# The seventh product of a batch in the first product's bank, and the last small store from ScalarE's queue

**Profile.** How to read it: one execution, slowest core, us unless ns; L and a number is a source line. 1 busy time by engine, 2 the same in 40 slices (tenths; PEclk the granted TensorE clock), 3 DMA queues, 4 the chain that set the end, 5 groups by cost and what they waited for, 6 DMA issues and landing times.

```text
span 346.0 us, 5143 instructions
## 1 busy us (share of the span) xinstructions
PE 341.4 (99%) x1896; PEld 310.8 (90%) x1896; DVE 215.7 (62%) x561; ACT 100.3 (29%) x230; POOL 96.3 (28%) x101
## 2 busy tenths in 40 slices
PE   8999999999999999999999999999999999999995
PEld 7999999999999998899899899889889889989984
DVE  4997889875954296738447555654654753834722
ACT  5663122032233231413413323322421331341110
POOL 3002603623957470500500500320140050050000
PEclk9999999999999999999999999999999999999999
DMA  8952685462170596260150033034034026012002
GB/s 243 289 201 85 208 304 199 162 273 80 61 224 3 203 417 259 74 196 0 61 170 40 33 123 114 21 105 147 1 116 154 0 72 198 1 61 89 0 31 92
DMA packets 20733, 44.21 MB, mean 128 GB/s; under 512 B 4579, under 2 KB 12003, under 8 KB 20452
## 3 DMA queue, kind: packets, MB, share of 16 engines
q1 hardware_dynamic: 20418, 43.75, 36.0%
q10 hardware_dynamic: 290, 0.14, 0.2%
HBM read 27.54 MB, written 16.64 MB: 128 GB/s over the span
## 4 chain that ended last, share of the span: by engine, by line
PE 93%; DMA 3%; DVE 3%; ACT 0%; issue 0%; DVEq 0%; SPq 0%
PE ps L1066 37%; PE ps L987 26%; PE ps L1019 12%; PE ps L978 7%; PE ps L1047 6%; DMA x_raw<-xT 3%; PE ps L1031 3%; PE ps L959 1%; DVE s L251 1%; DVE x L251 1%; PE ps L1043 0%; PE ps L996 0%; PE ps L1028 0%; DVE o_sb L895 0%; ACT x L248 0%
## 5 line engine op out<-in xcount | busy, mean ns | idle before, releaser
L987 PE MATMUL ps<-wf_hl,wc_hl 128*128 128x456 f32 (+1 forms) x504 | 89.4, 339 | 0.0
L987 PEld LDWEIGHTS ps<-wf_hl,wc_hl 128*128 128x128 f32 x504 | 82.7, 188 | 6.4
L1019 PE MATMUL ps<-g,x 128*128 128x264 f32 x384 | 49.8, 285 | 0.0
L1019 PEld LDWEIGHTS ps<-g,x 128*128 128x128 f32 x384 | 48.7, 188 | 0.7
L1066 PE MATMUL ps<-back,s 128*128 128x456 f32 x192 | 45.1, 370 | 0.0
L1066 PEld LDWEIGHTS ps<-back,s 128*128 128x128 f32 x192 | 35.5, 188 | 4.2
L708 DVE SCALAR_TENSOR_TENSOR bsum<-wf_hl,bc,bsum 128x456 f32<-128x456 f32 (+1 forms) x48 | 35.7, 788 | 0.5 <-DVE tmp L784 0.2
L1066 PE MATMUL ps<-back,x 128*128 128x456 f32 x144 | 33.8, 370 | 0.0
L472 POOL TENSOR_TENSOR x_raw<-x_raw 128x512 f32<-128x512 f32 x8 | 10.3, 1290 | 77.4 <-DVE x L251 77.4
L248 ACT ACTIVATE s<-x_raw 128x512 fp32r<-128x512 f32 x32 | 19.2, 628 | 41.8 <-POOL x_raw L476 21.0
L1066 PEld LDWEIGHTS ps<-back,x 128*128 128x128 f32 x144 | 26.6, 188 | 2.5
(11 more groups left out here) (102 smaller groups left out, 443.9 us busy)
## 6 DMA issues: line engine op xcount, KB each, us to landing
x_raw<-xT SPq DMA_DIRECT2D x8, 1024.0 KB, 5.4
back<-t_dram SPq DMA_DIRECT2D x7, 912.0 KB, 8.5
t_dram<-stg SPq DMA_DIRECT2D x2, 2280.0 KB, 7.6
out<-o_sb SPq DMA_DIRECT2D x16, 256.0 KB, 2.1
out<-o_sb SPq DMA_DIRECT2D x16, 228.0 KB, 2.0
wc_raw<-wc SPq DMA_DIRECT2D x6, 512.0 KB, 3.5
wf_raw<-wf SPq DMA_DIRECT2D x5, 580.0 KB, 4.7
t_dram<-stg SPq DMA_DIRECT2D x2, 912.0 KB, 4.4
```

Source lines behind the costliest of these rows:

```text
L987: ins = pe.matmul(block_sums(q, b), wc_hl[q % 2][:, a, k * P:(k + 1) * P], wf_moving[b][:, m, k, :], start=(k == 0 and n == 0), stop=(k == ...
L1019: ins = pe.matmul(ps[CONV_BANK[h]][:, 0:CW], x[:, 2 * h + i % 2, a, i // 2, :], g[:, m, i, :], start=(i == 0 and n == 0), stop=False, skip ...
```

**Timings so far.**

- time, median of 3 runs: 348.23 us (348.02 to 348.3)
- profiled execution: 347.82 us, span 346.0 us
- TensorE matmul busy: 341.4 us, 99% of the span
- VectorE / ScalarE / GpSimd busy: 62% / 29% / 28%
- chain that ended last: PE 93%, DMA 3%, DVE 3%
- granted TensorE clock: 1.000
- TensorE's waits for VectorE's line 943: 2.6 us in all, 8 times, seen at the weight load of line 1031
- small store of 28 KB, last two of the kernel: median 1.8 us from issue to landing
- large store of 228 KB beside it, last two: median 2.0 us from issue to landing

**Computes.**

```python
def _L0_cond_ref(x, weight, bias, lora_a, lora_b, scaling, adapter_id):
    base = einsum('bsi,oi->bso', x, weight) + bias
    low = einsum('bsi,bri->bsr', x, lora_a[adapter_id])
    return base + scaling[adapter_id][:, None, None] * einsum('bsr,bor->bso', low, lora_b[adapter_id])

def _L0_ffn_ref(x, gate_w, base_w, base_b, lora_A, lora_B):
    weights, selected = top_k(einsum('bsd,ed->bse', x, gate_w), 2)
    weights = softmax(weights)
    w_full = sum(one_hot(selected, 8) * weights[..., None], axis=2)
    low = einsum('bsd,erd->ebsr', x, lora_A)
    lora_out = einsum('ebsr,eor,bse->bso', low, lora_B, w_full)
    return einsum('bsd,od->bso', x, base_w) + base_b + 2.0 * lora_out

x = x + _L0_ffn_ref(_L0_cond_ref(x, ..., itok), ...)
```

**Change tried.** The stack product, the seventh product P3 and the expert products of the block c12 are summed in bank A, which P1 and P2 used before, in place of bank C, where P5, the sixth, lies. VectorE gets one more addition per batch: it adds P5 from bank C to U2 in `c12`. The semaphores follow: P3's part waits for VectorE's last reading of bank A in this batch, the next P1 for the writing of c12, the next P5 for the new addition. In the last batch the store of 56 columns behind c12 is issued by ScalarE.

```diff
@@ sync
-            store_c12(B - 1)
+            sp.wait_ge(s_c12, B)
+            sp.dma_start(out[2 * B - 2, :, OUT0 + HALF:D], o_sb[:, 0, n2]).then_inc(s_st12, 16)
@@ scalar, at its end
+            act.wait_ge(s_c12, B)
+            store_side(act, TPB * B - TPB, s_st12)
@@ vector
             def write_c12(b):
-                dve.wait_ge(s_u2, b + 1)
+                dve.wait_ge(s_u2p5, b + 1)
                 dve.wait_ge(s_x12, b + 1)
-                dve.tensor_tensor(o_sb[:, 0, wide2], ps[C_BANK][:, 0:WIDE], o_sb[:, 0, wide2], ALU.add).then_inc(s_c12, 1)
+                dve.tensor_tensor(o_sb[:, 0, wide2], ps[A_BANK][:, 0:WIDE], o_sb[:, 0, wide2], ALU.add).then_inc(s_c12, 1)
...
                 dve.tensor_tensor(c22, half_sums(C_BANK), c22, ALU.add).then_inc(s_q5, 1)
+                dve.wait_ge(s_u2, b + 1)
+                dve.tensor_tensor(c12, half_sums(C_BANK), c12, ALU.add).then_inc(s_u2p5, 1)
                 dve.wait_ge(s_q5, b + 1)
@@ tensor
                 if b:
-                    pe.wait_ge(s_side11, b)
+                    pe.wait_ge(s_c12, b)
                 product(b, P1, A_BANK, True, ...)
...
                 if b:
-                    pe.wait_ge(s_c12, b)
+                    pe.wait_ge(s_u2p5, b)
                 product(b, P5, C_BANK, True)
...
-                pe.wait_ge(s_q5, b + 1)
-                stack_product(0, C_BANK, *half_cols[2], skip=SIDE).then_inc(s_cfree, 1)
-                product(b, P3, C_BANK, False)
-                expert_products(0, wide2, C_BANK).then_inc(s_x12, 1)
+                pe.wait_ge(s_side11, b + 1)
+                stack_product(0, A_BANK, *half_cols[2], skip=SIDE, start=True).then_inc(s_cfree, 1)
+                product(b, P3, A_BANK, False)
+                expert_products(0, wide2, A_BANK).then_inc(s_x12, 1)
```

More of the change, by code:

```diff
@@ L239, in adaln_ffn @@
         s_q5 = sem("u3_plus_p5_ready")
+        s_u2p5 = sem("u2_plus_p5_ready")
         s_c11, s_c21, s_c22, s_c12 = (sem(f"c{n}_read") for n in (11, 21, 22, 12))
@@ L284, in half_sums, with store_side @@
             return ps[bank][:, SIDE:WIDE]
+        def store_side(engine, t, stored):
+            engine.dma_start(out[t, :, 0:SIDE], o_sb[:, t % TPB, 0:SIDE]).then_inc(stored, 16)
         def load_block(engine, k, b):
@@ L392, in store_second_half @@
                 sp.dma_start(out[t, :, OUT0 + HALF:D], o_sb[:, t % TPB, n2]).then_inc(stored, 16)
-                sp.dma_start(out[t, :, 0:SIDE], o_sb[:, t % TPB, 0:SIDE]).then_inc(stored, 16)
+                store_side(sp, t, stored)
             def store_c12(b):
```

**Outcome.** New time over old: 0.9976, so close to no change.

The changed kernel takes 347.29 us (median of 12 runs, 346.3 to 348.29), the kernel before 348.16 us (12 runs, 347.5 to 348.47). The ratio is 0.9976, 95% interval 0.9968 to 0.9985: faster by 0.87 us, clear of the scatter, and about half of the 1.63 us that were forecast from 348.23 to 346.6 us. The time lies near the upper end of the predicted range of 346.0 to 347.4 us.

What follows compares the result with a forecast made beforehand. The prediction took TensorE to set the time, its chain of waits running through the matmuls, with VectorE partly idle. 348.23 less 1.4 (wait) less 0.25 (end) gave 346.6 us, 8 times in 10 between 346.0 and 347.4 us.

Steps and rivals of the forecast that it cites:

- The wait: Ahead of the seventh product, TensorE's wait for VectorE's read of the sixth's bank goes: 0.17 us a batch, 1.4 us in eight.
- The addition on VectorE: Behind the sum c22, one more addition of 0.63 us a batch; VectorE's 1.07 us idle time takes up most of the delay.
- The end: Last two stores, issued 0.38 us apart before, start together from two queues; the larger ends the kernel 0.2 to 0.3 us earlier.
- The slower outcome: At the end, ScalarE's idle queue delivers its store late, say by 2.5 us: about 349.2 us; chance of slower 0.03.

Runs made afterwards that it cites:

- the first comparison: The whole changed kernel against the kernel before, 12 runs each: 347.29 us against 348.16 us, ratio 0.9976.
- the second: The whole changed kernel timed once more, unaltered, against the kernel before: 347.03 us against 348.01 us, ratio 0.9977.
- the bank change alone: The changed kernel with both last stores back on SyncE's queue; bank, waits and additions as changed: 346.85 us, ratio to the kernel before 0.9967.

**Why the prediction was half right.**

**The wait: right.** The prediction said that ahead of the seventh product TensorE waits 0.17 us a batch until VectorE has read the sixth product's bank, and that opening the seventh in the first product's bank removes 1.4 us in eight batches. That is the main cause of the measured gain. On the chain the step went from 0.38 to 0.21 us, a batch from 27.70 to 27.54 us, which makes 1.3 us in eight. With the wait alone put back into the changed kernel, all else kept, the step took 0.45 us and the kernel 348.67 us, 1.64 us more than the changed kernel beside it (347.03 us); the step was dearer there than the 0.38 us of the kernel before, so this is somewhat more than the change removed. In the three profiles that have the new bank without the wait, batches and end together took 224.25 us on average, in the three with the old bank 225.69 us: 1.44 us less. That this meets the 1.4 us so closely is partly luck: the first batch shrank by 0.33 us (28.00 against 28.33 us on average), twice what the step gives, and the end lost 0.06 us in those that had the second queue.

**The addition on VectorE: right.** The prediction said that one more addition a batch lies off the path. VectorE's idle time ahead of the write of c12 shrank from 1.07 to 0.72 us and no wait of TensorE for it stands in the profile; an addition of the same size that reads no bank, put alone into the kernel before, left it at 348.03 us against 348.14 us (ratio 0.9995, 0.9982 to 1.0009).

**The end: wrong.** The prediction took 0.25 us off because the last two stores would "start together" from two queues and the larger would then end the kernel. They did start together, but the small store landed 2.2 us after its issue on ScalarE's queue where it had taken 1.8 us on SyncE's, which ate the 0.38 us of earlier issue: the small store and not the larger one was the last to land, as before. From the start of the last VectorE operation to the end of the span it took 3.37 to 3.43 us in the four profiles with the second queue and 3.32 to 3.35 us in the three without. The store alone, in the kernel before, gave 348.12 against 348.01 us. The term should have been 0 (these profiles make it a loss of some 0.06 us). The Trainium skill, in "DMA: Bandwidth & Descriptors", section "Issuing engines are not separate DMA queues", says that transfers started by different engines run on the same 16 DMA engines and interleave, so that a second issuing engine saves only the time of issue. The trace agrees that this saving is all there was, and here even it did not reach the end; that the two stores interleaved is not shown by these views. The slower outcome that the prediction named, a store that ScalarE's idle queue delivers 2.5 us late, did not come about; no row shows the 2.5 us, and added to 346.6 us they give 349.1 and not 349.2 us.

**What the sum left out: the scatter of the first stage.** The prediction took 1.4 us off the median as if the stage ahead of the batches were the same in every execution. It is not. In seven profiles, whose code for this stage is the same, the batches begin between 120.12 and 121.46 us, and two things of the first 31.5 us decide it. One is the moment from which TensorE runs at the full 2.4 GHz: by the trace's record of the granted clock it lies between 3.80 and 7.12 us, and a 128x128 weight load takes mostly 0.27 to 0.33 us ahead of it and 0.19 us behind it. Where the clock rose at 5.13 to 5.26 us the batches began at 120.12 to 120.19 us, where it rose at 7.07 and 7.12 us at 120.92 and 120.95 us. The other is when the weights land, which decided one profile of the seven: ScalarE waited 3.17 us for one load (1.34 us in the kernel before), TensorE stood idle for 1.03 us, and the batches began at 121.46 us although the clock had risen at 3.80 us. The same changed program began them at 120.14 us in another execution. Its runs spread from 346.3 to 348.29 us. Of the 1.44 us that batches and end gained, 0.87 us arrived in the first comparison and 0.98 us in the second, and 1.16 us with the bank change alone (348.01 to 346.85 us).

**What stays open.** Between 0.3 and 0.6 us of the gain are missing in the medians. By the profiles they lie ahead of the batches, since the stretch behind is the same to 0.02 us in all three that have the new bank without the wait; for executions without a profile this is not shown. That the changed program begins later on average, and not only by the draw of its executions, is not shown. ScalarE's store alone (348.12 us) and an addition alone (348.03 us) do not make it so. One thing speaks for it: less the stretch from the beginning of the batches to the end, as its one profile has it, the median leaves 122.20 to 122.45 us for the kernel before and for these two, and 122.60 to 123.05 us for all four measurements with the new bank, the one with the wait put back among them. This is an estimate, with one profile to each kernel, and medians of runs that spread over 2 us leave some tenths undecided.

**What to carry to other kernels.**

Where TensorE fills the span, look for the weight load with idle time in brackets, but take the price from the chain, not from the idle time: 0.32 us idle cost 0.17 us here, and 0.39 us idle 0.24 us (0.45 - 0.21), since part of it passes while matmuls in the pipe still run. A wait for a bank could be bought off here with another free bank and an addition on an engine that had idle time at that point. Before two stores are spread over two queues, see whether the end hangs on their issue or on their landing; and when a gain is below 0.5%, cut the span at the stage that scatters and compare the stretch behind it, as 224.25 against 225.69 us did here with profiles whose beginnings lie up to 1.3 us apart.

**What the runs showed that had not been expected.**

A small store of 28 KB took 1.8 us from issue to landing when it went out 0.38 us behind a store of 228 KB on the same queue, and 2.2 us when it went out at the same time from another queue: it landed 2.2 us after the end of VectorE's last operation both times. One load among eight in a first stage with the same code in each kernel held ScalarE up for 1.34 us in one execution and 3.17 us in another, where TensorE then stood idle for 1.03 us. And TensorE, at work since 1.01 us in every execution, came to its full clock between 3.80 and 7.12 us; a rise 2 us later put the batches 0.8 us back, as much as the change was seen to gain.
